# Spectrum product from bf16 halves, normalisation on ScalarE: the combine-and-correlate stage of a two-layer kernel

## The chip, the cores and the metric

One core of one Trainium2 chip runs the whole program in one launch. The metric is the device time of an execution in microseconds; lower is better. The engines are TensorE (PE; PEld is its weight load), VectorE (DVE), ScalarE (ACT), GpSimd (POOL) and SyncE (SP); each works through its own instruction queue in order, and queues wait for one another on semaphores.

## The reference, cut to what matters

Two layers over 128 batches of 128 tokens with 256 channels. Layer 0: masked attention from `x` to `ctx`, then a mixture of 8 experts with a capacity. Layer 1: a correlation attention, then a feed-forward network with ternary weights. Each part adds to `x` through a layer norm and a gate. The stage that is changed takes the experts' output into the residual and makes the mean correlation spectrum of each batch:

```python
comb = jnp.where(kept[:, None], eout[flat], t)      # each token's row of the experts' output
out = (comb * factor[:, None]).reshape(B, S, D)     # its gated sum with x is the new residual
...
q = (queries @ Wq + bq).reshape(B, Lq, H, DK)       # queries: layer norm of the residual
k = (keys @ Wk + bk).reshape(B, Lk, H, DK)          # keys: ctx
qf, kf = jnp.fft.rfft(qt), jnp.fft.rfft(kt)         # along the sequence
c = qf.real * kf.real + 1j * -(qf.imag * kf.imag)
corr = jnp.fft.irfft(c, n=Lq)
mean_value = jnp.mean(corr, axis=(1, 2))            # over heads and channels; top 9 delays follow
```

## The kernel before

The program is a row of stages with a barrier between them: attention, slots of the tokens, dispatch, experts, then `combine_and_correlate`, then `pick_delays`, `delayed_values` and `ternary_ffn`. The residual `xres` stays in SBUF all the time. Only `combine_and_correlate` (line 1284 on) is touched.

It has a preparation and a loop. The preparation folds the query and key weights into one 256x257 matrix `gm` (line 1355 on) and a bias row `brow`. The loop goes over 128 batches; a batch is one tile of 128 tokens by 256 channels. Each engine has its own loop, written out by hand (`quads`: four batches a round; `steps`: pairs); nothing plans the order but the order of the calls and the semaphores. For batch b:

- SP loads the context rows into one of two `cin` buffers (line 1399).
- GpSimd gathers the tokens' rows of the experts' output from DRAM by an indirect DMA, `gather` (line 1409), into one of `AHEAD = 4` buffers `eo`. Its row index is copied by VectorE's `name_row` (line 1496).
- ScalarE's `weigh` (line 1469) scales and shifts the gathered rows to `u`, of which there are two buffers; VectorE's `update` (line 1501) adds that to the residual.
- VectorE takes `stats` (line 1509) and `aggregate` (line 1517) of the new row; GpSimd's `deviation` makes the variance plus epsilon (line 1418) and its power -0.5 (line 1422, `rs`); VectorE's `normalise` (line 1523) writes `xh`.
- TensorE's `spectra` transforms the context (line 1439, fp32) and, transposed, `xh` (line 1446, fp32, two blocks of 128 channels); ScalarE evacuates the first to `cf` (line 1483) and the second to `xfT` (line 1487). There is one `xfT`.
- TensorE's `product` (line 1455, fp32, two blocks, and line 1456, the bias row in bf16) multiplies `xfT` by `gm`; it stands between the two transforms of the next batch. VectorE's `reduce` (line 1531) multiplies it by `cf` and sums, `keep_sum` (line 1536) stores the sum in `spec`.

How far each call runs ahead, in iteration b of its engine's loop:

| engine | order of calls in iteration b |
|---|---|
| GpSimd | deviation(b+1), gather(b+4) |
| ScalarE | weigh(b+2), evacuate cf(b), copy xfT(b) |
| VectorE | name_row(b+4), update(b+1), reduce(b-2), normalise(b), stats(b+1), keep_sum(b-2), aggregate(b+1) |
| TensorE | context transform(b), product(b-1), transform(b) |

Of the kernel before, what the change touches and what calls it, by code (L numbers as in the profile page):

```python
# [15 lines left out]
P = 128  # L16
D = 256
# [1264 lines left out]
def combine_and_correlate(nc, ctx, K):  # L1282
# [12 lines left out]
        return new_signal(nc, K, "e_" + name)  # L1295

    dft = sb("dft", [P, P])
    gm = sb("gm", [P, DC, DX])
    brow = sb("brow", [3, DX], BF16)
    dc = sb("dc", [3, P], BF16)  # L1300
    banks = [psum(f"bank{i}") for i in range(8)]
# [2 lines left out]
    with ExitStack() as prep, nc.Block() as block:  # L1304
# [3 lines left out]
        bk = prep.enter_context(nc.sbuf_tensor("e_bk", [P, DC], F32))  # L1308
        rest = prep.enter_context(nc.sbuf_tensor("e_rest", [1, 3, DX], F32))
        part = prep.enter_context(nc.sbuf_tensor("e_part", [1, 3, DX], BF16))  # L1310
        parts, placed = sem("parts"), sem("parts_placed")

        @block.sync
        def _(sp):
# [32 lines left out]
        @block.vector  # L1347
        def _(dve):
            dve.memset(dc[:, :], 0.0).then_inc(w_ready, 1)
            dve.wait_ge(w_turned, 1)  # L1350
            for i in range(2):
                ins = dve.tensor_copy(wT[:, i].rearrange("p c d -> p (c d)"), banks[i][:, :])
            ins.then_inc(w_ready, 1)
            dve.wait_ge(g_mm, 1)
            for m in range(DC):
                dve.tensor_copy(gm[:, m, 0:D], banks[2 + m][:, 0:D])
                dve.tensor_copy(gm[:, m, D:DX], banks[4 + m][:, 0:1])
            dve.tensor_scalar(rest[:, 0, 0:D], banks[6][0:1, 0:D], float(P), None, ALU.mult)
            dve.tensor_scalar(rest[:, 0, D:DX], banks[7][0:1, 0:1], float(P), None, ALU.mult).then_inc(parts, 1)
            for i in range(3):  # L1360
                dve.wait_ge(parts, 2 * i + 1)
                dve.tensor_copy(part[:, i, :], rest[:, i, :]).then_inc(parts, 1)
                if i < 2:
                    dve.wait_ge(parts, 2 * i + 2)
                    dve.tensor_tensor(rest[:, i + 1, :], rest[:, i, :], part[:, i, :], ALU.subtract
                                      ).then_inc(parts, 1)
            dve.wait_ge(w_ready, 1)
            dve.memset(dc[:, 0:1], 1.0).then_inc(w_ready, 1)
            dve.wait_ge(w_ready, 3)

    AHEAD = 4
    at = sb("at", [P, AHEAD], U32)
# [3 lines left out]
    grow = sb("grow", [P, n])  # L1376
    shift = sb("shift", [P, n])
    xh = sb("xh", [P, 2, D])
    xfT = sb("xfT", [P, DC * P])
    cf = sb("cf", [P, 2, DX])  # L1380
    prod = sb("prod", [P, DX])
    pc = sb("pc", [P, 1])
    st, mv, ve, rs = sb("st", [P, 6]), sb("mv", [P, 2, 2]), sb("ve", [P, 1]), sb("rs", [P, 2])
    xb, cb, gb = banks[0:2], banks[2:4], banks[4:6]
    ctl = [sem("ctx0"), sem("ctx1")]
    got = [sem(f"got{r}") for r in range(AHEAD)]
    ats, factors, us, xs, bn, mvs, ves, rss, xhs = (sem(x) for x in (
        "at", "factors", "u", "x", "bn", "mv", "ve", "rs", "xhat"))
    xfmm, cfmm, xfs, cfs, gmm, prods, ps, preset = (sem(x) for x in (
        "xf_mm", "cf_mm", "xf", "cf", "g_prod", "prod", "p", "preset"))  # L1390

    with nc.Block() as block:

# [8 lines left out]
        @block.gpsimd  # L1402
        def _(pool):
            def gather(b, r):
                pool.wait_ge(ats, b + 1)
                if not first(b, AHEAD):
                    pool.wait_ge(us, b - AHEAD + 1)
                pool.sem_inc(K.passed, 1)
                pool.indirect_dma_start(  # L1409
                    out=eo[:, r, :], out_offset=None, in_=K.eout[:, :],  # L1410
                    in_offset=bass.IndirectOffsetOnAxis(ap=at[:, r:r + 1], axis=0)).then_inc(got[r], 16)

            def deviation(b, p):
                if not first(b, 1):
                    pool.wait_ge(rss, b)
                pool.wait_ge(mvs, b + 1)
                pool.sem_inc(K.passed, 1)
                pool.tensor_scalar(ve[:, :], mv[:, p, 1:2], LN_EPS, 1.0, ALU.add, ALU.mult).then_inc(ves, 1)
                pool.wait_ge(ves, b + 1)
                if not first(b, 2):  # L1420
                    pool.wait_ge(xhs, b - 1)
                pool.tensor_tensor(rs[:, p:p + 1], ve[:, :], K.half[:, :], ALU.pow).then_inc(rss, 1)

            for r in range(AHEAD):
                gather(r, r)
            deviation(0, 0)
            for b, r, h in quads(pool, n):
                if not last(b, n, 1):
                    deviation(b + 1, (r + 1) % 2)
                if not last(b, n, AHEAD):  # L1430
                    gather(b + AHEAD, r)

        @block.tensor
        def _(pe):
            def spectra(b, p, h):
                pe.wait_ge(ctl[p], 16 * h + 16)
                if not first(b, 2):
                    pe.wait_ge(cfs, b - 1)
                pe.matmul(cb[p][:, 0:D], dft[:, :], cin[:, p, :], start=True, stop=True).then_inc(cfmm, 1)
                if not first(b, 1):  # L1440
                    product(b - 1, 1 - p)
                pe.wait_ge(xhs, b + 1)
                if not first(b, 2):
                    pe.wait_ge(xfs, b - 1)
                for c in range(DC):
                    mm = pe.matmul(xb[p][:, c * P:(c + 1) * P], xh[:, p, c * P:(c + 1) * P], dft[:, :],
                                   start=True, stop=True)
                mm.then_inc(xfmm, 1)

            def product(b, p):  # L1450
                pe.wait_ge(xfs, b + 1)
                if not first(b, 2):
                    pe.wait_ge(prods, b - 1)
                for c in range(DC):
                    pe.matmul(gb[p][:, 0:DX], xfT[:, c * P:(c + 1) * P], gm[:, c, :], start=c == 0, stop=False)
                pe.matmul(gb[p][:, 0:DX], dc[:, :], brow[:, :], start=False, stop=True).then_inc(gmm, 1)

            for b, p, h in steps(pe, n):
                spectra(b, p, h)
            product(n - 1, 1)  # L1460

        @block.scalar
        def _(act):
            def weigh(b, r, h):

                act.wait_ge(got[r], 16 * h + 16)
                if not first(b, 2):
                    act.wait_ge(xs, b - 1)
                act.activation(u[:, r % 2, :], eo[:, r, :], ACT.Identity, bias=shift[:, bass.ds(b, 1)],
                               scale=K.wexp[:, bass.ds(b, 1)]).then_inc(us, 1)  # L1470

            act.wait_ge(factors, 2)
            act.wait_ge(preset, 2)
            weigh(0, 0, 0)
            weigh(1, 1, 0)
            for b, r, h in quads(act, n):
                p = r % 2
                if not last(b, n, 2):
                    weigh(b + 2, (r + 2) % AHEAD, h + (r + 2) // AHEAD)
                act.wait_ge(cfmm, b + 1)  # L1480
                if not first(b, 2):
                    act.wait_ge(prods, b - 1)
                act.activation(cf[:, p, 0:D], cb[p][:, 0:D], ACT.Copy).then_inc(cfs, 1)
                act.wait_ge(xfmm, b + 1)
                if not first(b, 1):
                    act.wait_ge(gmm, b)
                act.activation(xfT[:, :], xb[p][:, 0:D], ACT.Copy).then_inc(xfs, 1)

        @block.vector
        def _(dve):  # L1490
# [20 lines left out]
            def aggregate(b, p):  # L1511
                dve.wait_ge(bn, b + 1)
                if not first(b, 2):
                    dve.wait_ge(ves, b - 1)
                    dve.wait_ge(xhs, b - 1)
                dve.sem_inc(K.passed, 1)
                dve.bn_aggr(mv[:, p, :], st[:, :]).then_inc(mvs, 1)

            def normalise(b, p):
                dve.wait_ge(rss, b + 1)  # L1520
                if not first(b, 2):
                    dve.wait_ge(xfmm, b - 1)
                dve.tensor_scalar(xh[:, p, :], row_of(b), mv[:, p, 0:1], rs[:, p:p + 1],
                                  ALU.subtract, ALU.mult).then_inc(xhs, 1)

            def reduce(b, p):
                dve.wait_ge(gmm, b + 1)
# [17 lines left out]
            for r in range(AHEAD):  # L1545
                name_row(r, r)
            dve.wait_ge(factors, 2)
            update(0, 0)
            stats(0)
            aggregate(0, 0)  # L1550
            for b, r, h in quads(dve, n):
                p = r % 2
                if not last(b, n, AHEAD):
                    name_row(b + AHEAD, r)
                if not last(b, n, 1):
                    update(b + 1, 1 - p)
                if not first(b, 2):
                    reduce(b - 2, p)
                normalise(b, p)
                if not last(b, n, 1):  # L1560
                    stats(b + 1)
                if not first(b, 2):
                    keep_sum(b - 2)
                if not last(b, n, 1):
                    aggregate(b + 1, 1 - p)
            for b in (n - 2, n - 1):
                reduce(b, b % 2)
                keep_sum(b)
# [639 lines left out]
```

## Time and profile before

| what | value |
|---|---|
| time, median of 3 runs | 3646.55 us (3646.52 to 3657.11) |
| the profiled execution's own time | 3666.31 us |
| its span | 3664.7 us |
| PE, DVE, ACT, POOL busy in the span | 84%, 65%, 46%, 29% |
| the loop of the stage, first context DMA to last stored sum | 2501.2 to 2828.4 us |

The shares are over the whole span, and the stages differ; the stage of the change is about 9% of it and is read by itself. An instruction's row gives its start and its duration. A gap after "idle before" names what released the engine. A DMA that GpSimd issues has a row on GpSimd for the issue alone; its landing shows as what ended a wait elsewhere. Rows of TensorE and of the other engines overlap at their ends, so a pace is read from start to start.

### The profile page before, as it was taken

How to read it: one execution, taken by the hardware profiler on the slowest of the kernel's cores; microseconds unless marked ns; L12 is line 12 of the kernel's file. 1: busy time of each engine (PE TensorE's matmuls, PEld its weight loads, DVE VectorE, ACT ScalarE, POOL GpSimd, SP SyncE). 2: the span in 40 equal slices, each digit the busy share in tenths (PEclk: the TensorE clock that was granted, in tenths of full speed). 3: DMA queues.
4: the chain of work that ended last, by engine and by line, in shares of the span. 5: the costliest groups of instructions: out<-in, count | busy, mean ns of one | idle time of the engine just before them, and what ended most of it. 6: DMA issues, size and time to landing. Idle time of an engine off the chain costs nothing. (4 is left out here: it accounts for less than half of the span.)

```text
span 3664.7 us, 91872 instructions
## 1 busy us (share of the span) xinstructions
PE 3061.6 (84%) x29146; PEld 2171.3 (59%) x29326; DVE 2371.3 (65%) x5252; ACT 1676.5 (46%) x3317; POOL 1053.6 (29%) x1862
## 2 busy tenths in 40 slices
PE   3888888888888880159999999997998898999998
PEld 2666666666666660036666666664665795565565
DVE  3888888888888878722222222225776337999997
ACT  1444545444544433522222222223554237888886
POOL 2222222212222215731101111005775802333333
PEclk8999999999999985579999999998999999999999
DMA  3444444444444423232223222112332550000001
GB/s 95 115 130 117 125 122 122 124 115 125 121 125 114 128 60 106 98 97 70 59 61 79 70 70 59 47 41 83 107 108 84 131 150 13 29 29 29 23 29 35
DMA packets 342489, 315.15 MB, mean 86 GB/s; under 512 B 127315, under 2 KB 317782, under 8 KB 342358
## 3 DMA queue, kind: packets, MB, share of 16 engines
q1 hardware_dynamic: 305142, 244.18, 25.2%
q0 software_dynamic: 16096, 48.25, 4.2%
q10 hardware_dynamic: 21120, 20.97, 1.8%
q8 instruction: 82, 1.34, 0.2%
q14 instruction: 49, 0.40, 0.0%
HBM read 164.73 MB, written 125.99 MB: 79 GB/s over the span
## 5 line engine op out<-in xcount | busy, mean ns | idle before, releaser
L1215 PE MATMUL d_hb<-d_tT,d_w 128*128 128x512 bf16 x1820 | 454.8, 385 | 145.1 <-DMA d_tT<-parts 107.9
L1273 DVE SCALAR_TENSOR_TENSOR d_hT<-d_hb,d_hT 128x512 bf16<-128x512 f32 x320 | 221.2, 691 | 543.9 <-ACT d_hT L1253 543.9
L1227 PE MATMUL d_yb<-d_w,d_hT 128*128 128x256 bf16 x3840 | 458.4, 273 | 0.0
L1253 ACT ACTIVATE d_hT<-d_hb 128x512 bf16<-128x512 f32 x320 | 191.0, 597 | 550.2 <-PE d_hb L1215 532.7
L1227 PEld LDWEIGHTS d_yb<-d_w,d_hT 128*128 128x128 bf16 x3840 | 375.7, 98 | 94.7
L1215 PEld LDWEIGHTS d_hb<-d_tT,d_w 128*128 128x128 bf16 x1920 | 186.6, 99 | 333.0 <-issue 135.4
L647 ACT ACTIVATE a_pT<-a_st,a_maddT 128x1024 f32<-128x1024 f32 x256 | 285.1, 1114 | 173.4 <-PE a_st L505 173.4
L722 DVE TENSOR_REDUCE a_negm<-a_s 128x8 f32<-128x1024 f32 x256 | 311.7, 1218 | 37.1 <-PE a_s L491 36.7
L1855 PE MATMUL h_bank<-h_wp,h_hT 128*128 128x256 bf16 x2048 | 265.1, 273 | 0.7 <-DVE h_hT L2034 0.7
L1843 PE MATMUL h_bank<-h_xT,h_wf 128*128 128x512 bf16 x945 | 249.6, 381 | 8.2 <-issue 2.9
L1855 PEld LDWEIGHTS h_bank<-h_wp,h_hT 128*128 128x128 bf16 x2048 | 200.3, 98 | 78.1 <-DVE h_hT L2034 1.0
L760 DVE RECIPROCAL a_coT<-a_pv 128x256 f32<-128x256 f32 x128 | 224.9, 1757 | 15.6 <-PE a_pv L550 14.6
L2034 DVE SCALAR_TENSOR_TENSOR h_hT<-h_hf,h_lnw,h_hT 128x512 bf16<-128x512 f32 x256 | 203.7, 805 | 37.8 <-ACT h_hT L1927 37.8
L674 ACT ACTIVATE a_tT<-a_f 128x256 f32<-128x256 f32 x128 | 49.0, 383 | 387.9 <-PE a_f L563 387.9
L461 POOL TENSOR_SCALAR a_ve<-a_mv 128x1 f32<-128x1 f32 x128 | 24.4, 190 | 653.9 <-DVE a_mv L717 653.9
L1409 POOL DMA_INDIRECT e_eo<-eout,e_at x128 | 128.3, 1002 | 264.4 <-DVE e_at L1496 229.5
L491 PE MATMUL a_s<-a_kst,a_qst 49*128 49x128 bf16 x2048 | 107.4, 227 | 106.0 <-DMA a_kst<-mask_rows 94.3
L1195 POOL CAST d_w<-d_staging 128x2048 bf16<-128x2048 f32 x14 | 26.4, 1884 | 582.1 <-PE d_yb L1227 538.2
L1927 ACT ACTIVATE h_hT<-h_hf,h_lnw 128x512 bf16<-128x512 f32 x256 | 184.8, 722 | 15.7 <-PE h_bank L1855 0.8
L505 PE MATMUL a_st<-a_qst,a_kst 51*128 51x128 bf16 x2048 | 109.5, 229 | 87.1 <-DMA a_qst<-a_nm 86.8
L1923 ACT ACTIVATE h_hf<-h_bank 128x512 f32<-128x512 f32 x256 | 150.2, 587 | 61.5 <-PE h_bank L1843 61.3
L546 PE MATMUL a_pv<-a_pT,a_vz 128*32 128x128 f32 x4096 | 172.0, 289 | 0.9 <-ACT a_pT L647 0.9
(292 smaller groups left out, 6625.9 us busy)
## 6 DMA issues: line engine op xcount, KB each, us to landing
stacked<-a_stg SPq DMA_DIRECT2D x384, 128.0 KB, 2.1
a_qst<-stacked SPq DMA_DIRECT2D x128, 192.0 KB
a_kst<-stacked SPq DMA_DIRECT2D x128, 192.0 KB
parts<-a_zeros SPq DMA_DIRECT2D x128, 160.0 KB, 2.5
eout<-d_ys ACTq DMA_DIRECT2D x40, 512.0 KB
xres<-x SPq DMA_DIRECT2D x128, 128.0 KB
a_cin<-ctx SPq DMA_DIRECT2D x128, 128.0 KB
e_cin<-ctx SPq DMA_DIRECT2D x128, 128.0 KB
```

The source lines that it names most:

```text
L546: pe.matmul(pvbank[32 * i:32 * i + 32, u * P:(u + 1) * P], vz[:, buf, h, :], pT[:, u, tt, i, :], start=tt == 0, stop=tt == 1)
L647: act.activation(pT[:, u].rearrange("p t i k -> p (t i k)"), stbank[:, :], ACT.Exp, bias=maddT[:, bass.ds(b, 1)]).then_inc(exps, 1)
L722: dve.tensor_reduce(negm[:, :, u * half:(u + 1) * half], sbank[:, :].rearrange("p (t i k) -> p t i k", t=2, i=half), AX.X, ALU.max, negate ...
L760: dve.reciprocal(coT[:, :], pvbank[:, D:2 * D]).then_inc(rds, 1)
L1215: mm = pe.matmul(bank[:, 0:G], w1[:, ep, wp, c * FF + f * P:c * FF + (f + 1) * P], tT[:, p, tp, c, :], start=k == 0, stop=k == 5)
L1227: mm = pe.matmul(yb[s][:, 0:D], hT[:, f % RING, hp, s * P:(s + 1) * P], w2[:, ep, wp, f * D:(f + 1) * D], start=f == 0 and hp == 0 and wp ...
L1253: act.activation(hT[:, f % RING, 0, :], hb[f % 2][:, 0:G], ACT.Relu).then_inc(hh, 1)
L1273: dve.scalar_tensor_tensor(hT[:, f % RING, 1, :], hb[f % 2][:, 0:G], 0.0, hT[:, f % RING, 0, :], ALU.max, ALU.subtract).then_inc(hl, 1)
L1843: mm = pe.matmul(hb[f % 2][:, :], wf[:, c, f * P:(f + 1) * P], xT[:, p, part, c, :], start=k == 0, stop=k == 3)
L1855: mm = pe.matmul(y_of(p, s), hT[:, f % RH, part, s * P:(s + 1) * P], wp[:, f, :], start=f == 0 and part == 0 and s % 2 == 0, stop=f == FC ...
L1927: act.activation(hT[:, f % RH, 0, :], hf[:, f, :], ACT.Copy, scale=lnw[:, f:f + 1]).then_inc(hh, 1)
L2034: dve.scalar_tensor_tensor(hT[:, f % RH, 1, :], hf[:, f, :], lnw[:, f:f + 1], hT[:, f % RH, 0, :], ALU.mult, ALU.subtract).then_inc(hl, 1)
```

## The change

The product is taken in bf16: the folded matrix `gm` is split in the preparation into a high and a low bf16 half (four more subtractions on VectorE). ScalarE writes the high half of `xfT`, now in two buffers; VectorE's new `low` subtracts it from PSUM and writes the low half. `product` makes three products of halves (high by high, high by low, low by high), each of two blocks, so six bf16 matmuls in place of two in fp32, and it stands after the transform of the next batch. The normalisation moves from VectorE to ScalarE, as scale times row plus shift; GpSimd computes the shift, minus mean times `rs`, in a new step `sh` at the end of `deviation`. Some calls run further ahead:

| engine | order of calls in iteration b |
|---|---|
| GpSimd | deviation(b+2), gather(b+4) |
| ScalarE | weigh(b+3), normalise(b+1), evacuate cf(b), copy high half(b) |
| VectorE | name_row(b+4), update(b+2), reduce(b-2), stats(b+2), keep_sum(b-2), aggregate(b+2), low(b) |
| TensorE | context transform(b), transform(b), product(b-1) |

```diff
-    gm = sb("gm", [P, DC, DX])
+    gm = sb("gm", [P, 2, DC, DX], BF16)
...
-    xfT = sb("xfT", [P, DC * P])
+    xfT = sb("xfT", [P, 2, 2, DC * P], BF16)
...
                 pool.tensor_tensor(rs[:, p:p + 1], ve[:, :], K.half[:, :], ALU.pow).then_inc(rss, 1)
+                pool.wait_ge(rss, b + 1)
+                pool.sem_inc(K.passed, 1)
+                pool.tensor_scalar(sh[:, p:p + 1], mv[:, p, 0:1], rs[:, p:p + 1], -1.0, ALU.mult, ALU.mult
+                                   ).then_inc(shs, 1)
...
             deviation(0, 0)
+            deviation(1, 1)
             for b, r, h in quads(pool, n):
-                if not last(b, n, 1):
-                    deviation(b + 1, (r + 1) % 2)
+                if not last(b, n, 2):
+                    deviation(b + 2, r % 2)
                 if not last(b, n, AHEAD):
                     gather(b + AHEAD, r)
...
-                if not first(b, 1):
-                    product(b - 1, 1 - p)
                 pe.wait_ge(xhs, b + 1)
                 if not first(b, 2):
-                    pe.wait_ge(xfs, b - 1)
+                    pe.wait_ge(xls, b - 1)
...
             def product(b, p):
-                pe.wait_ge(xfs, b + 1)
+                pe.wait_ge(xls, b + 1)
...
-                for c in range(DC):
-                    pe.matmul(gb[p][:, 0:DX], xfT[:, c * P:(c + 1) * P], gm[:, c, :], start=c == 0, stop=False)
+                for xp, gp in ((0, 0), (0, 1), (1, 0)):
+                    for c in range(DC):
+                        pe.matmul(gb[p][:, 0:DX], xfT[:, p, xp, c * P:(c + 1) * P], gm[:, gp, c, :],
+                                  start=c == 0 and xp == 0 and gp == 0, stop=False)
...
                 spectra(b, p, h)
+                if not first(b, 1):
+                    product(b - 1, 1 - p)
...
+            def normalise(b, p):
+                act.wait_ge(shs, b + 1)
+                if not first(b, 2):
+                    act.wait_ge(xfmm, b - 1)
+                act.sem_inc(K.passed, 1)
+                act.activation(xh[:, p, :], K.xres[:, bass.ds(b * D, D)], ACT.Identity, bias=sh[:, p:p + 1],
+                               scale=rs[:, p:p + 1]).then_inc(xhs, 1)
...
-                if not last(b, n, 2):
-                    weigh(b + 2, (r + 2) % AHEAD, h + (r + 2) // AHEAD)
+                if not last(b, n, 3):
+                    weigh(b + 3, (r + 3) % AHEAD, h + (r + 3) // AHEAD)
+                if not last(b, n, 1):
+                    normalise(b + 1, 1 - p)
...
-                act.activation(xfT[:, :], xb[p][:, 0:D], ACT.Copy).then_inc(xfs, 1)
+                act.activation(xfT[:, p, 0, :], xb[p][:, 0:D], ACT.Copy).then_inc(xfs, 1)
...
+            def low(b, p):
+                dve.wait_ge(xfs, b + 1)
+                dve.tensor_tensor(xfT[:, p, 1, :], xb[p][:, 0:D], xfT[:, p, 0, :], ALU.subtract).then_inc(xls, 1)
...
-                if not last(b, n, 1):
-                    update(b + 1, 1 - p)
+                if not last(b, n, 2):
+                    update(b + 2, p)
                 if not first(b, 2):
                     reduce(b - 2, p)
-                normalise(b, p)
-                if not last(b, n, 1):
-                    stats(b + 1)
+                if not last(b, n, 2):
+                    stats(b + 2)
                 if not first(b, 2):
                     keep_sum(b - 2)
-                if not last(b, n, 1):
-                    aggregate(b + 1, 1 - p)
+                if not last(b, n, 2):
+                    aggregate(b + 2, p)
+                low(b, p)
```

## Rows read from the trace of the kernel before

**Rows 1.** Windows: us, busy us (count) PE, PEld, DVE, ACT, POOL; granted clock; DMA share; GB/s
```profile
2480.00:2500.00 20.00, 7.62 (x32) 5.85 (x32) 4.36 (x15) 0.00 (x0) 0.00 (x0) 0.59 0.12 30
2620.00:2670.00 50.00, 49.17 (x224) 30.59 (x224) 38.49 (x163) 25.43 (x61) 36.15 (x61) 1.00 0.39 107
```

**Rows 2.** Waits of the stage, 2520 to 2812 us: total us, times, longest us
```profile
ACT e_xfT L1487 <- PE e_bank L1446: 95.0, 115, 1.3
...
ACT e_u L1469 <- DMA e_eo<-eout,e_at: 48.3, 109, 2.8
...
POOL e_ve L1418 <- DVE e_mv L1517: 26.4, 80, 0.7
```

**Rows 3.** Timeline, one batch, TensorE's ring: start us, us, engine, line, operation [idle before]
```profile
2664.89 1.14 PE L1455 MATMUL e_bank<-e_gm,e_xfT 128*128 128x257 f32 x4
...
2666.17 0.71 PE L1446 MATMUL e_bank<-e_dft,e_xh 128*128 128x128 f32 x4
...
2666.91 0.38 ACT L1487 ACTIVATE e_xfT<-e_bank 128x256 f32<-128x256 f32 x1 [0.68 <-PE e_bank L1446]
...
2667.35 1.14 PE L1455 MATMUL e_bank<-e_gm,e_xfT 128*128 128x257 f32 x4
```

**Rows 4.** Timeline, the same stretch: the gather, GpSimd, ScalarE and VectorE, in order of time
```profile
2664.29 0.99 POOL L1409 DMA_INDIRECT e_eo<-eout,e_at  x1 [0.29 <-POOL e_rs L1422]
...
2665.76 0.15 DVE L1496 COPY e_at<-read 128x1 uint32 x1 [0.35 <-issue]
...
2667.26 0.42 DVE L1509 BATCH_NORM_STATS2 e_st<-xres 128x6 f32 x1
...
2667.80 0.60 ACT L1469 ACTIVATE e_u<-e_eo,e_shift,wexp 128x256 f32<-128x256 f32 x1 [0.50 <-DMA e_eo<-eout,e_at]
2667.86 0.18 DVE L1517 BATCH_NORM_AGGREGATE e_mv<-e_st 128x2 f32<-128x6 f32 x1
2667.99 0.15 DVE L1496 COPY e_at<-read 128x1 uint32 x1
2668.24 0.19 POOL L1418 TENSOR_SCALAR e_ve<-e_mv 128x1 f32<-128x1 f32 x1 [0.53 <-DVE e_mv L1517]
2668.30 0.36 ACT L1483 ACTIVATE e_cf<-e_bank 128x256 f32<-128x256 f32 x1
...
2668.52 0.56 POOL L1422 TENSOR_TENSOR e_rs<-e_ve,half 128x1 f32<-128x1 f32 x1
2668.57 0.48 DVE L1501 SCALAR_TENSOR_TENSOR xres<-xres,e_grow,e_u 128x256 f32 x1 [0.42 <-ACT e_u L1469]
...
2668.97 0.42 DVE L1531 CUSTOM_DVE_ANT_0 e_prod<-e_bank,e_cf 128x257 f32<-128x257 f32 x1
...
2669.31 0.41 DVE L1523 TENSOR_SCALAR e_xh<-xres,e_mv,e_rs 128x256 f32 x1
2669.36 1.00 POOL L1409 DMA_INDIRECT e_eo<-eout,e_at  x1 [0.29 <-POOL e_rs L1422]
...
2672.60 0.60 ACT L1469 ACTIVATE e_u<-e_eo,e_shift,wexp 128x256 f32<-128x256 f32 x1 [0.37 <-DMA e_eo<-eout,e_at]
```

**Rows 5.** Groups by line and shape, whole span: busy us, mean ns | idle before
```profile
L1855 PE MATMUL h_bank<-h_wp,h_hT 128*128 128x256 bf16 x2048 | 265.1, 273 | 0.7 <-DVE h_hT L2034 0.7
...
L1074 DVE TENSOR_TENSOR c_halves<-c_t,c_halves 128x256 bf16<-128x256 f32 x128 | 54.6, 426 | 23.1 <-ACT c_halves L1004 20.4
...
L668 ACT ACTIVATE a_xhat<-xres,a_sh,a_rs 128x256 f32 x116 | 69.5, 599 | 0.0
...
L456 POOL TENSOR_SCALAR a_sh<-a_mv,a_rs 128x1 f32<-128x1 f32 x128 | 33.9, 265 | 27.0 <-POOL a_rs L453 27.0
```

**Rows 6.** Timeline, start of the stage: first gather and the first weigh
```profile
2502.93 1.04 POOL L1409 DMA_INDIRECT e_eo<-eout,e_at  x1 [229.53 <-DVE e_at L1496]
...
2505.78 0.60 ACT L1469 ACTIVATE e_u<-e_eo,e_shift,wexp 128x256 f32<-128x256 f32 x1 [29.00 <-DMA e_eo<-eout,e_at]
```

**Rows 7.** One line's instructions, 1483: count, ns min/median/max, first and last start us
```profile
L1483 ACT ACTIVATE e_cf<-e_bank x128: 360/363/386, 2509.1 to 2824.0; 128x256 f32<-128x256 f32 x128
```

More of the change, by code:

```diff
@@ L1310, in combine_and_correlate @@
         part = prep.enter_context(nc.sbuf_tensor("e_part", [1, 3, DX], BF16))
-        parts, placed = sem("parts"), sem("parts_placed")
+        parts, placed, g_high = sem("parts"), sem("parts_placed"), sem("g_high")
         @block.sync
@@ L1355, in _ @@
             for m in range(DC):
-                dve.tensor_copy(gm[:, m, 0:D], banks[2 + m][:, 0:D])
-                dve.tensor_copy(gm[:, m, D:DX], banks[4 + m][:, 0:1])
+                dve.tensor_copy(gm[:, 0, m, 0:D], banks[2 + m][:, 0:D]).then_inc(g_high, 1)
+                dve.tensor_copy(gm[:, 0, m, D:DX], banks[4 + m][:, 0:1]).then_inc(g_high, 1)
+            dve.wait_ge(g_high, 4)
+            for m in range(DC):
+                dve.tensor_tensor(gm[:, 1, m, 0:D], banks[2 + m][:, 0:D], gm[:, 0, m, 0:D], ALU.subtract
+                                  ).then_inc(w_ready, 1)
+                dve.tensor_tensor(gm[:, 1, m, D:DX], banks[4 + m][:, 0:1], gm[:, 0, m, D:DX], ALU.subtract
+                                  ).then_inc(w_ready, 1)
             dve.tensor_scalar(rest[:, 0, 0:D], banks[6][0:1, 0:D], float(P), None, ALU.mult)
@@ L1368, in _ @@
             dve.memset(dc[:, 0:1], 1.0).then_inc(w_ready, 1)
-            dve.wait_ge(w_ready, 3)
+            dve.wait_ge(w_ready, 7)
     AHEAD = 4
@@ L1382, in combine_and_correlate @@
     pc = sb("pc", [P, 1])
-    st, mv, ve, rs = sb("st", [P, 6]), sb("mv", [P, 2, 2]), sb("ve", [P, 1]), sb("rs", [P, 2])
+    st, mv, ve = sb("st", [P, 6]), sb("mv", [P, 2, 2]), sb("ve", [P, 1])
+    rs, sh = sb("rs", [P, 2]), sb("sh", [P, 2])
     xb, cb, gb = banks[0:2], banks[2:4], banks[4:6]
@@ L1386, in combine_and_correlate @@
     got = [sem(f"got{r}") for r in range(AHEAD)]
[L1387 to L1390, printed above, removed]
+    ats, factors, us, xs, bn, mvs, ves, rss, shs, xhs = (sem(x) for x in (
+        "at", "factors", "u", "x", "bn", "mv", "ve", "rs", "sh", "xhat"))
+    xfmm, cfmm, xfs, xls, cfs, gmm, prods, ps, preset = (sem(x) for x in (
+        "xf_mm", "cf_mm", "xf_high", "xf_low", "cf", "g_prod", "prod", "p", "preset"))
     with nc.Block() as block:
@@ L1470, in weigh @@
                                scale=K.wexp[:, bass.ds(b, 1)]).then_inc(us, 1)
+            def normalise(b, p):
[5 more added lines that the diff above has]
+                               scale=rs[:, p:p + 1]).then_inc(xhs, 1)
             act.wait_ge(factors, 2)
             act.wait_ge(preset, 2)
-            weigh(0, 0, 0)
-            weigh(1, 1, 0)
+            for r in range(3):
+                weigh(r, r, 0)
+            normalise(0, 0)
             for b, r, h in quads(act, n):
                 p = r % 2
-                if not last(b, n, 2):
-                    weigh(b + 2, (r + 2) % AHEAD, h + (r + 2) // AHEAD)
+                if not last(b, n, 3):
+                    weigh(b + 3, (r + 3) % AHEAD, h + (r + 3) // AHEAD)
+                if not last(b, n, 1):
+                    normalise(b + 1, 1 - p)
                 act.wait_ge(cfmm, b + 1)
@@ L1484, in _ @@
                 act.wait_ge(xfmm, b + 1)
-                if not first(b, 1):
-                    act.wait_ge(gmm, b)
-                act.activation(xfT[:, :], xb[p][:, 0:D], ACT.Copy).then_inc(xfs, 1)
+                if not first(b, 2):
+                    act.wait_ge(gmm, b - 1)
+                act.activation(xfT[:, p, 0, :], xb[p][:, 0:D], ACT.Copy).then_inc(xfs, 1)
         @block.vector
@@ L1513, in aggregate @@
                 if not first(b, 2):
-                    dve.wait_ge(ves, b - 1)
-                    dve.wait_ge(xhs, b - 1)
+                    dve.wait_ge(shs, b - 1)
                 dve.sem_inc(K.passed, 1)
                 dve.bn_aggr(mv[:, p, :], st[:, :]).then_inc(mvs, 1)
[L1519 to L1524, printed above, removed]
+            def low(b, p):
+                dve.wait_ge(xfs, b + 1)
+                dve.tensor_tensor(xfT[:, p, 1, :], xb[p][:, 0:D], xfT[:, p, 0, :], ALU.subtract).then_inc(xls, 1)
             def reduce(b, p):
@@ L1547, in _ @@
             dve.wait_ge(factors, 2)
-            update(0, 0)
-            stats(0)
-            aggregate(0, 0)
+            for r in range(2):
+                update(r, r)
+                stats(r)
+                aggregate(r, r)
             for b, r, h in quads(dve, n):
```

## The prediction

> **What bounds the kernel now.** The change touches one stage, combine-and-correlate, so I read that stage alone. In its middle TensorE is busy in 49.17 of 50 us, VectorE in 38.49, GpSimd in 36.15 and ScalarE in 25.43, at a granted clock of 1.00, the 2.4 GHz level [rows 1]. Such shares don't yet say which order sets the pace, so I went to the waits: the longest is that of the copy of the spectrum (`xfT`) for its matmuls, 115 times, 95.0 us [rows 2]. The timeline of one batch closes the ring that this wait belongs to: product at 2664.89, transform at 2666.17 (1.28 us later), copy at 2666.91 (0.74 later), next product at 2667.35 (0.44 later): 2.46 us [rows 3]. There is one `xfT`, so product(b) stands between copy(b) and transform(b+1). Over the stage the evacuations of the context spectrum (line 1483) start from 2509.1 to 2824.0, 128 of them: 314.9/127 = 2.48 us for a batch, one longer stall included [rows 7].
>
> But the other engines run only a little ahead. ScalarE's `weigh` waits 109 times for a gathered row, GpSimd's `deviation` 80 times for the aggregate [rows 2]. These waits are links of a second ring, and the change moves its links; that is the main step.
>
> **The product on TensorE.** Removed: two fp32 matmuls (four records), with their bias matmul 1.28 us from product to transform [rows 3]. Added: six bf16 ones. The nearest row is 128x256 bf16, mean 273 ns with the pipeline's latency in it, 265.1 us busy for 2048, so 0.13 us each [rows 5]. Six make 0.78, the bias matmul 0.13 more, together some 0.9: TensorE gains 0.37 us a batch. With two `xfT` buffers and the product placed after the next transform the ring of rows 3 opens too. Left is TensorE's own work, below 2.46 us, so TensorE no longer sets the pace if anything else needs longer.
>
> **VectorE and ScalarE.** VectorE loses the normalisation (0.33 us from 2668.97+0.34 to the next statistics; the instruction is 0.41 [rows 4]) and gets `low`, one subtraction from PSUM to bf16; the nearest row, 128x256 to bf16, has 426 ns [rows 5]. So nothing is won there. ScalarE gets the normalisation as an Identity with scale and bias; the same form stands in the attention stage at 599 ns [rows 5]. ScalarE's batch is then 0.60+0.60+0.36+0.38 = 1.9 us, below its pace: by busy time this costs nothing. In the preparation four subtractions are added on VectorE, two wide ones at 0.43 and two of one column at about 0.15 [rows 4, 5]: 1.2 us, once.
>
> **GpSimd.** It gets `sh`. The same instruction in the attention stage takes 265 ns after 27.0/128 = 0.21 us of waiting for the power before it [rows 5]. GpSimd's batch without waits on others: gather 1.00, 0.20 to 0.32 to the variance step (an estimate: the hop of 0.20 from VectorE, and a little over the gaps of 0.28 around it), 0.28 to the power, 0.56, then 0.21+0.27 for `sh`, 0.28 to the next gather [rows 4, 5]: 2.8 to 2.9 us. That is already more than 2.46.
>
> **The ring through the gather, and what the moved calls do to it.** GpSimd's queue goes deviation, gather, deviation, gather. Before, iteration b holds deviation(b+1), then gather(b+4): the gather stands behind the deviation of a batch three older than its own. The change runs the deviations two ahead, deviation(b+2), but leaves the gathers four ahead. Gather(b+4) now stands behind deviation(b+2), two batches apart. Deviation(b+2) needs aggregate(b+2), that needs update(b+2), that needs weigh(b+2), and that needs gather(b+2). So the ring gather(b+2) to gather(b+4) has two batches in it where it had three.
>
> It also gets longer. In ScalarE's iteration b-1 the order is weigh(b+2), normalise(b), evacuate(b-1), copy(b-1). VectorE closes its iteration with low(b-1), which waits for copy(b-1), and only then comes update(b+2). So between weigh(b+2) and update(b+2), now 0.17 us apart, stand three more ScalarE instructions and `low`. What queues behind the wait in `low` is everything of VectorE's next iteration.
>
> The ring once around, start to start, from aggregate's end, from [rows 4] where nothing else is named:
> - to the variance step 0.20, to the power 0.28, the power 0.56, to `sh` and through it 0.21+0.27 [rows 5], to the gather 0.28: 1.80.
> - from the gather's start to the start of the `weigh` that uses it. The gather at 2664.29 and the weigh at 2667.80 are both the 67th of their line, 3.51 us; the gather at 2669.36 (the 69th) has its weigh at 2672.60, 3.24 us. In the quiet start of the stage the first pair is 2502.93 and 2505.78, 2.85 us [rows 6]. In the changed stage batches are rarer, so load lies between; I take 3.10, ends 2.85 and 3.51.
> - ScalarE: weigh to next 0.50, normalise the same (same form), evacuation 0.36 less the overlap of 0.10 = 0.26, copy 0.38 [rows 3]: 1.64.
> - VectorE: hop from ScalarE 0.17, `low` 0.43 [rows 5], name 0.10 with its overlap, 0.10 to the update (estimate: the hop above is its upper end, 0 the lower), update 0.40, reduce 0.34, statistics to aggregate 0.60, aggregate 0.18: 2.32.
> - Every fourth batch VectorE idles 0.35 us before naming a row, where it otherwise overlaps by 0.05; that lies in every second round of one of the two interleaved rings, which share the engines: 0.20 a round.
>
> Sum 1.80+3.10+1.64+2.32+0.20 = 9.06 us for two batches, 4.53 us a batch. By the ends of the gather alone it is 4.41 and 4.74. The twenty hops are each read to about 0.03 us, another 0.3 us a batch at worst.
>
> The gather's row shows 1.00 us on GpSimd, and its data is used 1.9 to 2.5 us after that row ends [rows 4, 6]. The Trainium skill, "DMA: Bandwidth & Descriptors", section on the anatomy of a SWDGE DMA, puts one such DMA at 2.0 us plus its bytes over 436 GB/s, which for 128x256 f32 is an estimate of 2.30 us. Counted from the gather's start that would make the ring 8.26 us and the batch 4.13, about 51 us less in all; the rows, 2.85 and up, speak for the longer price.
>
> **The sum.** 127 steps at 4.53 are 575.3 us against 314.9: +260.4. The preparation adds 1.2. The tail from the last evacuation changes by about a microsecond either way: 0. Together +262 us. Of the profiled execution, 3666.3 us, that makes 3928; the runs shown have a median of 3646.55, 20 us less than the profiled one, and the difference carries over as it is: 3909 us.
>
> TensorE will work about 1.9 of 4.5 us, and where it was as idle as that the granted clock was 0.59, that is mostly the 1.2 GHz level (2480 to 2500, 7.62 of 20 us busy [rows 1]). Even with all its work doubled, 3.8 us, TensorE stays under 4.53, and transform(b) has a whole batch between normalise(b) and copy(b): I cost that at nothing; if the cover failed, it would be part of 0.7 us a batch.
>
> **The rivals.**
> 1. *GpSimd's own queue sets the pace* (the gathers are early enough, the ring slack). 2.85 us a batch: (2.85-2.48)x127 = +47, 3694 us. For it: 2.8 us follows without any reading of order. Against: gathers behind deviations are in the code, and in the kernel before `weigh` already waits 109 times for a gather that had three batches.
> 2. *The two-batch ring without the detour* (weigh to update direct, copy and `low` off it, because ScalarE and VectorE get far enough ahead). The ring is 9.06 less normalise, evacuation, copy, `low`, the name and its step, 0.50+0.26+0.38+0.43+0.20 and 0.20 for the loop head = 7.1, 3.55 a batch: +136, 3783 us. Against: the queues are in order, and weigh(b+2) comes right ahead of copy(b-1) in ScalarE's.
> 3. *Faster.* TensorE was the fullest engine of the stage; relieved, the stage falls to the next, GpSimd, whose `sh` would fit into its waits for VectorE (26.4 us of them [rows 2], 0.22 a batch) and cost nothing: 1.00+0.20+0.28+0.56+0.28 = 2.32 us, (2.32-2.48)x127 = -20, 3626 us. It decides if the ring were under 4.64 us for two batches; from the gather's start to its use alone it takes 2.85 or more of that. The Trainium skill, "Perfetto Trace Analysis", section on the most-contended engine, says to improve the engine with the highest occupancy first; by that rule this change goes the right way.
>
> **How the numbers follow.** The two-batch ring with its detour 0.82, GpSimd's queue 0.07, the shorter ring 0.07, faster 0.03, and 0.01 that the changes cancel. The forecast is the first, 3909 us. Its own bounds are 4.41 to 4.74 a batch, 3894 to 3936; with the hops' reading error I make it 3862 to 3955, which holds about 8 in 10, since the rivals lie below. A measurement tells about 0.3%, 11 us, from no change: faster 0.03, same 0.01, slower 0.96.
>
> **What the profile after would show.** Right: the evacuations (line 1483 before) spread over some 575 us; the largest waits of the stage are `weigh` for the gather's DMA (over 2 us a batch), `low` or the update for ScalarE, the variance step for the aggregate, and the last three follow each other in the timeline; no engine is busy for much over 60% of it; GpSimd under 65%. Gather to weigh between 2.8 and 3.5 us. If instead GpSimd is full, rival 1 holds; if VectorE's update starts 0.17 us after its `weigh`, rival 2. The forecast is wrong if the gather's landing shrinks under 2 us or if a queue order is other than I read it.

## The result and the profile after

The changed kernel takes 3902.21 us (median of 4, 3897.55 to 3908.92), the kernel before 3651.83 (median of 4, taken beside it and earlier): 1.0685 times as long, 95% interval 1.0664 to 1.0705, or 250 us more. The forecast was 3909.

The profiled execution takes 3908.92 us, 242.6 more than that of before. The evacuations of the context spectrum, one for a batch, are line 1508 now. One line's instructions, count, ns min/median/max, first and last start:

```profile
L1508 ACT ACTIVATE e_cf<-e_bank x128: 357/361/385, 2506.2 to 3068.9; 128x256 f32<-128x256 f32 x128
```

They spread over 3068.9-2506.2 = 562.7 us, 4.43 a batch, where [rows 7] has 314.9, 2.48 a batch: +247.8 us. Before the first of them the changed kernel is 2.9 us earlier, after the last 2.3 us shorter, which is the rest of the 242.6. So the whole loss lies in this loop, and every batch has its part in it.

The waits of the loop, us in total, times, longest:

```profile
ACT e_u L1483 <- DMA e_eo<-eout,e_at: 310.1, 99, 5.0
DVE e_xfT L1545 <- ACT e_xfT L1512: 290.4, 119, 4.7
PEld e_bank L1456 <- ACT e_xh L1491: 167.5, 78, 4.3
...
POOL e_ve L1425 <- DVE e_mv L1541: 94.1, 32, 3.4
```

The longest wait in [rows 2] was that of the copy for TensorE. It is gone from the list. In its place ScalarE's `weigh` waits 3.1 us at a time for gathered rows (48.3 us in [rows 2]), and behind it stand `low`, the transform and the variance step. The windows (busy us and count of PE, PEld, DVE, ACT, POOL, granted clock, DMA share, GB/s) show no full engine:

```profile
2600.00:2650.00 50.00, 37.61 (x147) 23.87 (x148) 21.27 (x92) 19.43 (x48) 22.39 (x44) 0.69 0.20 58
2700.00:2750.00 50.00, 35.98 (x154) 23.46 (x152) 21.88 (x95) 17.94 (x45) 22.34 (x44) 0.73 0.19 55
```

TensorE was busy 49.17 of 50 us in [rows 1], GpSimd 36.15; now it is 36 to 38 and 22. The granted clock fell from 1.00 to 0.69 to 0.73, between the 1.2 and the 2.4 GHz level, after TensorE had lost its back-to-back work; that stretches TensorE's rows, but none of them lies on the ring that follows.

The timeline of one round of the ring, start, duration, engine, line:

```profile
2743.77 0.60 ACT L1483 ACTIVATE e_u<-e_eo,e_shift,wexp 128x256 f32<-128x256 f32 x1 [4.55 <-DMA e_eo<-eout,e_at]
...
2744.28 0.58 ACT L1491 ACTIVATE e_xh<-xres,e_sh,e_rs 128x256 f32 x1
2744.77 0.36 ACT L1508 ACTIVATE e_cf<-e_bank 128x256 f32<-128x256 f32 x1
...
2745.03 0.37 ACT L1512 ACTIVATE e_xfT<-e_bank 128x256 bf16<-128x256 f32 x1
2745.43 0.42 DVE L1545 TENSOR_TENSOR e_xfT<-e_bank,e_xfT 128x256 bf16<-128x256 f32 x1 [4.26 <-ACT e_xfT L1512]
2745.77 0.14 DVE L1521 COPY e_at<-read 128x1 uint32 x1
2745.83 0.48 DVE L1526 SCALAR_TENSOR_TENSOR xres<-xres,e_grow,e_u 128x256 f32 x1
...
2746.23 0.42 DVE L1552 CUSTOM_DVE_ANT_0 e_prod<-e_bank,e_cf 128x257 f32<-128x257 f32 x1
...
2746.57 0.42 DVE L1534 BATCH_NORM_STATS2 e_st<-xres 128x6 f32 x1
...
2747.17 0.18 DVE L1541 BATCH_NORM_AGGREGATE e_mv<-e_st 128x2 f32<-128x6 f32 x1
...
2747.54 0.18 POOL L1425 TENSOR_SCALAR e_ve<-e_mv 128x1 f32<-128x1 f32 x1 [2.71 <-issue]
...
2747.81 0.56 POOL L1429 TENSOR_TENSOR e_rs<-e_ve,half 128x1 f32<-128x1 f32 x1
...
2748.59 0.26 POOL L1432 TENSOR_SCALAR e_sh<-e_mv,e_rs 128x1 f32<-128x1 f32 x1 [0.21 <-POOL e_rs L1429]
...
2749.43 1.03 POOL L1416 DMA_INDIRECT e_eo<-eout,e_at  x1 [0.58 <-DVE e_at L1521]
...
2752.44 0.60 ACT L1483 ACTIVATE e_u<-e_eo,e_shift,wexp 128x256 f32<-128x256 f32 x1 [4.05 <-DMA e_eo<-eout,e_at]
```

Read it from `weigh` to `weigh`, 2743.77 to 2752.44: three more ScalarE instructions (1.63 us to the copy's end), `low` 0.03 us later, name, update, reduce, statistics, aggregate (1.95 to its end at 2747.35), the variance step, power, shift and the gather's start (2.08), and 3.01 us until the gathered rows are used. That is 8.67 us, and it is two batches: the weigh between them, at 2746.76, belongs to the other of two interleaved rings. The mean over the batches 10 to 117 is 9.00. In every second round of the ring shown VectorE's loop end comes on top: in the round from 2752.44, `weigh` to update takes 2.57 us in place of 2.06. In the other ring the variance step at times stands behind a gather in GpSimd's queue, up to 0.78 us after the aggregate in place of 0.19. The last ten batches are quicker, 3.63 us each, so the mean over all 127 steps is 4.43 a batch.

### The profile page after: what moved, and what is told of

Its sections match the earlier page's. It is cut to its first block and busy times, and to the rows that moved or that the text cites. A ratio compares the mean times of both kernels' runs of the same rounds, so it can differ in the third digit from the quotient of the medians.

```text
span 3907.3 us, 92887 instructions
## 1 busy us (share of the span) xinstructions
PE 3171.8 (81%) x29582; PEld 2234.2 (57%) x29582; DVE 2365.8 (61%) x5256; ACT 1724.6 (44%) x3445; POOL 1086.0 (28%) x1990
## 5 line engine op out<-in xcount | busy, mean ns | idle before, releaser
L1215 PE MATMUL d_hb<-d_tT,d_w 128*128 128x512 bf16 x1920 | 467.3, 384 | 140.6 <-DMA d_tT<-parts 109.0
L1865 PE MATMUL h_bank<-h_xT,h_wf 128*128 128x512 bf16 x1024 | 264.7, 382 | 1.4 <-DVE h_xT L2052 1.4
L1483 ACT ACTIVATE e_u<-e_eo,e_shift,wexp 128x256 f32<-128x256 f32 x128 | 76.7, 599 | 387.4 <-DMA e_eo<-eout,e_at 359.5
L1456 PE MATMUL e_bank<-e_dft,e_xh 128*128 128x128 f32 x512 | 125.7, 390 | 140.3 <-ACT e_xh L1491 140.0
L1545 DVE TENSOR_TENSOR e_xfT<-e_bank,e_xfT 128x256 bf16<-128x256 f32 x128 | 54.4, 425 | 305.2 <-ACT e_xfT L1512 305.1
L1456 PEld LDWEIGHTS e_bank<-e_dft,e_xh 128*128 128x128 f32 x512 | 108.5, 280 | 187.7 <-ACT e_xh L1491 179.9
```

The lines of the kernel that those rows point to most:

```text
L1215: mm = pe.matmul(bank[:, 0:G], w1[:, ep, wp, c * FF + f * P:c * FF + (f + 1) * P], tT[:, p, tp, c, :], start=k == 0, stop=k == 5)
L1865: mm = pe.matmul(hb[f % 2][:, :], wf[:, c, f * P:(f + 1) * P], xT[:, p, part, c, :], start=k == 0, stop=k == 3)
```

## The experiments

The theory: a ring of two batches through gather, `weigh`, `low`, the aggregate and the deviation sets the pace, because deviations moved ahead of gathers and `low` sits before the update. The rivals: GpSimd's own queue, a shorter ring without the detour, and TensorE's relief. A batch's pace below is always the spread of the context evacuations over 127, in the one execution of a run that was profiled; the time ahead of it is the median of the run's executions.

**1. The gather ahead of the deviation.**

```diff
             for b, r, h in quads(pool, n):
-                if not last(b, n, 2):
-                    deviation(b + 2, r % 2)
                 if not last(b, n, AHEAD):
                     gather(b + AHEAD, r)
+                if not last(b, n, 2):
+                    deviation(b + 2, r % 2)
```

> The changed kernel with one edit: GpSimd issues gather(b+4) ahead of deviation(b+2) in each iteration, so a gather stands behind a deviation three batches older, not two. Ring theory: the ring of about 9.0 us (profile of the changed kernel) now spans three batches, 3.0 us a batch; GpSimd's own queue (gather 1.04, 0.2, 0.27, 0.56, 0.48, 0.3 to 0.6) floors it at 2.9 to 3.1. From 4.43 a batch that is about -175 us, some 3727 us. Rival, GpSimd's queue or the engines' work sets the pace: same instructions, no change, 3902 us.

```profile
L1508 ACT ACTIVATE e_cf<-e_bank x128: 358/362/386, 2503.4 to 2908.3; 128x256 f32<-128x256 f32 x128
```

3733.89 us, ratio to before 1.0228 (1.0195 to 1.026); 404.9/127 = 3.19 a batch. Two calls exchanged, nothing else, and 168 of the 250 us are gone: the order of gather and deviation carries most of the loss. What is left is not the ring over three batches, which would take 9.0/3 = 3.0, but GpSimd's own queue. In this run's trace the variance step starts 0.07 us after the gather ahead of it in all of the batches 10 to 117, so it waits for no aggregate any more; run 6 has that queue at 3.11, and run 5, which loosens the ring further, takes the same time as this run.

**2. `low` one iteration later.**

```diff
-                low(b, p)
+                if not first(b, 1):
+                    low(b - 1, 1 - p)
+            low(n - 1, (n - 1) % 2)
```

> The changed kernel with one edit: VectorE runs low(b-1) in place of low(b) at the end of iteration b, so that the update no longer stands behind ScalarE's normalise, evacuation and copy. Ring theory with the detour: of 9.0 us about 1.4 go (weigh to update 0.77 instead of 2.1), 3.8 us a batch, about -80 us, 3821 us. Rival, the ring never went through low: no change, 3902 us.

```profile
L1508 ACT ACTIVATE e_cf<-e_bank x128: 359/362/386, 2489.5 to 2969.0; 128x256 f32<-128x256 f32 x128
```

3810.34 us, ratio 1.0454 (1.0419 to 1.0489), 3.78 a batch. The detour through normalise, evacuation, copy and `low` was in the ring and cost 92 us of the 250.

**3. The kernel before with a shorter lead.**

```diff
-            for r in range(AHEAD):
+            for r in range(3):
                 gather(r, r)
...
-                if not last(b, n, AHEAD):
-                    gather(b + AHEAD, r)
+                if not last(b, n, 3):
+                    gather(b + 3, (r + 3) % AHEAD)
```

> The kernel before with one edit: gathers run three batches ahead, not four; nothing else of the change is in it. Ring theory: the ring of some 7.2 us (1.35 on GpSimd, 3.2 from the gather to its use, 0.77 to the update, 1.89 to the aggregate) now spans two batches, 3.6 us a batch against 2.48, about +142 us, 3794 us. Rival, three batches of 2.48 us are ample for a gather that lands in about 3 us: no change, 3652 us.

```profile
L1483 ACT ACTIVATE e_cf<-e_bank x128: 360/363/385, 2482.3 to 2925.5; 128x256 f32<-128x256 f32 x128
```

3769.43 us, ratio 1.0346 (1.0314 to 1.0377), 3.49 a batch: the same loss of a batch in the ring, without any other part of the change, makes the kernel before 1.0 us a batch slower. The expectation had 3.6; the gather to its use was 3.0 here, not 3.2.

**4. The shift twice.**

```diff
-                pool.tensor_scalar(sh[:, p:p + 1], mv[:, p, 0:1], rs[:, p:p + 1], -1.0, ALU.mult, ALU.mult
-                                   ).then_inc(shs, 1)
+                pool.tensor_scalar(sh2[:, p:p + 1], mv[:, p, 0:1], rs[:, p:p + 1], -1.0, ALU.mult, ALU.mult
+                                   ).then_inc(sh2s, 1)
+                pool.wait_ge(sh2s, b + 1)
+                pool.sem_inc(K.passed, 1)
+                pool.tensor_scalar(sh[:, p:p + 1], mv[:, p, 0:1], rs[:, p:p + 1], -1.0, ALU.mult, ALU.mult
+                                   ).then_inc(shs, 1)
```

> The changed kernel with the shift computed twice on GpSimd, one after the other (0.21 wait and 0.27 each). Ring theory: 0.48 us more in a ring of two batches, +0.24 a batch, about +30 us, 3932 us. Rival, GpSimd's queue is full: +0.48 a batch, +61 us, 3963 us. Rival, GpSimd is not on the path: no change, 3902 us.

```profile
L1513 ACT ACTIVATE e_cf<-e_bank x128: 358/362/386, 2503.9 to 3099.9; 128x256 f32<-128x256 f32 x128
```

3932.34 us, ratio 1.0773 (1.0742 to 1.0805), 4.69 a batch: 0.26 more, half of the 0.48 that a second shift adds to GpSimd's work. Half is what a ring of two batches charges; a full queue would charge all of it.

**5 and 6. What is left when the ring is slack.** Both edits of 1 and 2 together; and, on the changed kernel alone, row names and gathers six batches ahead:

```diff
                 if not last(b, n, 2):
                     deviation(b + 2, r % 2)
-                if not last(b, n, AHEAD):
-                    gather(b + AHEAD, r)
+                if not last(b, n, AHEAD + 2):
+                    gather(b + AHEAD + 2, (r + 2) % AHEAD)
...
-                if not last(b, n, AHEAD):
-                    name_row(b + AHEAD, r)
                 if not last(b, n, 2):
                     update(b + 2, p)
+                if not last(b, n, AHEAD + 2):
+                    name_row(b + AHEAD + 2, (r + 2) % AHEAD)
```

> The changed kernel with both edits: gather(b+4) ahead of deviation(b+2), and low(b-1) in place of low(b). Ring theory: 7.6 us over three batches, 2.5 a batch, so the ring no longer sets the pace and GpSimd's queue does, 0.58+1.04+0.2+0.27+0.56+0.48 = 3.1 a batch by the rows of the changed kernel: some 3735 us, hardly better than with the gather first alone (3734 us). If GpSimd's queue had no part, 2.5 a batch, 3658 us.

> The changed kernel with gathers and their row names six batches ahead in place of four (four buffers as before; the name is taken after the update). Order on GpSimd is as in the change. Ring theory: the ring spans four batches, 2.25 a batch, and GpSimd's queue, 3.1 a batch, sets the pace: some 3735 us, which would be the price of the first rival. If GpSimd's queue had no part, 2.3 a batch, 3630 us; if the lead of the gather is not the cause, no change, 3902 us.

3733.71 us (ratio 1.0247, 1.0204 to 1.0289) and 3724.63 (1.0212, 1.0173 to 1.0251), 3.09 and 3.06 a batch: two ways to loosen the ring end at one price. GpSimd's timeline with gathers six ahead shows whose it is:

```profile
2703.17 1.04 POOL L1427 DMA_INDIRECT e_eo<-eout,e_at  x1 [0.58 <-DVE e_mv L1553]
2704.28 0.18 POOL L1436 TENSOR_SCALAR e_ve<-e_mv 128x1 f32<-128x1 f32 x1
2704.54 0.68 POOL L1440 TENSOR_TENSOR e_rs<-e_ve,half 128x1 f32<-128x1 f32 x1
2705.44 0.27 POOL L1443 TENSOR_SCALAR e_sh<-e_mv,e_rs 128x1 f32<-128x1 f32 x1 [0.21 <-POOL e_rs L1440]
2706.28 1.04 POOL L1427 DMA_INDIRECT e_eo<-eout,e_at  x1 [0.58 <-DVE e_mv L1553]
```

From gather to gather 3.11 us, and nothing in it but 1.04 of issue, the three steps of the deviation and the gaps between them. So the change would lose some 80 us on GpSimd even with an ample lead. That is rival 1, and it was second in the queue, not absent.

**7 and 8. GpSimd relieved.** On the run with gathers six ahead: `low` late as in 2, and the shift computed on VectorE; then the variance plus epsilon on VectorE too.

```diff
+                dve.tensor_scalar(sh[:, p:p + 1], mv[:, p, 0:1], rs[:, p:p + 1], -1.0, ALU.mult, ALU.mult
+                                  ).then_inc(shs, 1)
...
+                dve.tensor_scalar(ve[:, p:p + 1], mv[:, p, 1:2], LN_EPS, 1.0, ALU.add, ALU.mult).then_inc(ves, 1)
```

> As the run with gathers six ahead, with low(b-1) in place of low(b), and the shift computed on VectorE (0.13 us there). GpSimd is left with gather, variance and power, as in the kernel before: 1.04+0.2+0.27+0.56+0.28 = 2.35 a batch; VectorE has 2.2. Theory (GpSimd's queue is the next bound): 2.35 to 2.45 a batch, 3630 to 3645 us, level with the kernel before or a little faster. If something else holds it near 3.1, 3735 us.

> As the run with the shift on VectorE, with the variance plus epsilon on VectorE too, so that GpSimd does the power and the gather alone: 1.04+0.2+0.56+0.28 = 2.1 a batch. VectorE then has some 2.2 to 2.3 with its loop ends. Theory: VectorE sets the pace, 2.3 a batch, 23 us faster than before, some 3623 us. If GpSimd's gather can't follow the power that closely, 2.4 or more, 3635 us and up.

3682.68 us (1.0112, 1.0056 to 1.0169) and 3665.3 (1.0054, 1.0034 to 1.0075), 2.70 and 2.62 a batch. Both expectations missed by some 40 us: GpSimd was no longer the bound, but VectorE's busy time was not it either. In run 7 the shift on VectorE waits for GpSimd's power, 55 times and 28.0 us between 2600 and 2750. That closes a ring of one batch through both engines, from aggregate to aggregate (2700.20 to 2702.79, 2.59 us); the shift itself took 0.21 us there, not 0.13. The timeline of run 8 shows another ring:

```profile
2701.53 0.39 DVE L1561 TENSOR_TENSOR e_xfT<-e_bank,e_xfT 128x256 bf16<-128x256 f32 x1
...
2701.98 0.84 PE L1469 MATMUL e_bank<-e_gm,e_xfT 128*128 128x257 bf16 x6 [0.66 <-DVE e_xfT L1561]
...
2702.76 0.28 PE L1471 MATMUL e_bank<-e_brow,e_dc 3*128 3x257 bf16 x1
...
2703.08 0.43 DVE L1568 CUSTOM_DVE_ANT_0 e_prod<-e_bank,e_cf 128x257 f32<-128x257 f32 x1 [0.34 <-PE e_bank L1471]
...
2703.43 0.42 DVE L1537 BATCH_NORM_STATS2 e_st<-xres 128x6 f32 x1
...
2704.03 0.18 DVE L1544 BATCH_NORM_AGGREGATE e_mv<-e_st 128x2 f32<-128x6 f32 x1
2704.12 0.39 DVE L1561 TENSOR_TENSOR e_xfT<-e_bank,e_xfT 128x256 bf16<-128x256 f32 x1
```

`low` at 2701.53 releases the product, its bias matmul ends at 2703.04, the reduce starts at 2703.08, and `low` of the next batch stands at 2704.12 behind statistics and aggregate: 2.59 us, a ring of one batch, made by moving `low` late.

**9. A shorter product alone.** On the kernel before:

```diff
-    gm = sb("gm", [P, DC, DX])
+    gm = sb("gm", [P, DC, DX], BF16)
...
-    xfT = sb("xfT", [P, DC * P])
+    xfT = sb("xfT", [P, DC * P], BF16)
```

> The kernel before with the matrix gm and xfT held in bf16, everything else as it was. It leaves the low halves of the product out, so it prices a shorter product alone: three bf16 matmuls in place of two in fp32 and one in bf16. TensorE's ring of 2.46 us falls by about 0.85. Theory: the next bounds are close behind, GpSimd's queue 2.35 and the gather's ring of 7.2 us over three batches, 2.4; so 2.4 a batch and some 10 us, 3637 us. If the product were worth its full time, 1.6 a batch, 3535 us.

3639.1 us, ratio 0.9963 (0.9947 to 0.9979), 2.43 a batch. The product is shorter, and the kernel gained only 0.05 a batch. `weigh` now waits for gathered rows in every batch (63 times, 74.2 us between 2600 and 2750), and the variance step follows the gather ahead of it after 0.23 us in the mean: the gather's ring and GpSimd's queue were that close, as the sum of the expectation had them. So much a shorter product alone was worth in the old order. The run leaves the low halves of the product out, so it does not price rival 3 as a whole.

**10. The product part of the change alone.** The bf16 halves, two `xfT` buffers, `low` and the moved product on the kernel before; normalisation and leads as they were there:

```diff
-                if not first(b, 1):
-                    product(b - 1, 1 - p)
...
                 spectra(b, p, h)
+                if not first(b, 1):
+                    product(b - 1, 1 - p)
...
                 if not last(b, n, 1):
                     aggregate(b + 1, 1 - p)
+                low(b, p)
```

> The kernel before with the product part of the change alone (bf16 halves, three products, two xfT buffers, low at the end of VectorE's iteration, product after the next transform); normalisation, deviations and their leads as before. Theory: low(b) puts VectorE into TensorE's ring: normalise to transform 0.46, to copy 0.74, copy 0.38, low 0.35, name, update and reduce 0.95: 2.9 us in a ring of one batch, some 50 us slower than before, 3697 us. If TensorE's gain counted, 2.35 to 2.4 a batch, 3635 us.

3703.6 us, ratio 1.0136 (1.0112 to 1.0161), 2.89 a batch, as summed. Alone, in its old order, the product part loses too: `low` ties VectorE into the ring that it was to open. Between 2600 and 2750 `low` waits for ScalarE's copy 53 times (27.8 us) and the transform for VectorE's normalisation 52 times (54.0 us).

**11. The order mended.** On the kernel of run 8, `low(b-1)` opens VectorE's iteration, the shift stands after the sum is stored, and ScalarE normalises after its two copies:

```diff
+                if not first(b, 1):
+                    low(b - 1, 1 - p)
                 if not last(b, n, 2):
                     update(b + 2, p)
...
                 if not last(b, n, 2):
                     aggregate(b + 2, p)
-                if not first(b, 1):
-                    low(b - 1, 1 - p)
...
-                if not last(b, n, 1):
-                    normalise(b + 1, 1 - p)
                 act.wait_ge(cfmm, b + 1)
...
                 act.activation(xfT[:, p, 0, :], xb[p][:, 0:D], ACT.Copy).then_inc(xfs, 1)
+                if not last(b, n, 1):
+                    normalise(b + 1, 1 - p)
```

> As the run with the power alone on GpSimd, with three calls moved: low(b-1) opens VectorE's iteration, the shift stands after the sums, and ScalarE normalises after its two copies. In that run a ring of one batch (low, product 1.1, reduce, statistics, aggregate, low: 2.6 us) set the pace by its rows; the new order gives the product a whole batch. Theory: VectorE's own queue is left, 2.2 to 2.4 a batch, 3612 to 3637 us. If that ring was not the bound, 2.6, 3665 us.

```profile
L1509 ACT ACTIVATE e_cf<-e_bank x128: 359/384/386, 2493.0 to 2779.7; 128x256 f32<-128x256 f32 x128
```

3619.74 us, ratio 0.9905 (0.988 to 0.993): faster than both kernels, 2.26 a batch. VectorE's timeline of one batch, from `low` to `low`:

```profile
2650.12 0.41 DVE L1561 TENSOR_TENSOR e_xfT<-e_bank,e_xfT 128x256 bf16<-128x256 f32 x1
2650.45 0.47 DVE L1529 SCALAR_TENSOR_TENSOR xres<-xres,e_grow,e_u 128x256 f32 x1
...
2650.91 0.42 DVE L1568 CUSTOM_DVE_ANT_0 e_prod<-e_bank,e_cf 128x257 f32<-128x257 f32 x1
...
2651.25 0.42 DVE L1537 BATCH_NORM_STATS2 e_st<-xres 128x6 f32 x1
...
2652.20 0.15 DVE L1551 TENSOR_SCALAR e_ve<-e_mv 128x1 f32<-128x1 f32 x1 [0.18 <-DVE e_mv L1544]
2652.28 0.41 DVE L1561 TENSOR_TENSOR e_xfT<-e_bank,e_xfT 128x256 bf16<-128x256 f32 x1
```

2.16 us with hardly a gap (0.18 ahead of the variance step, for the aggregate); every fourth batch has its loop end more. The bound is VectorE's own queue now: between 2600 and 2750 it waits for another engine once. TensorE's rows fill 48.42 of 50 us from 2600 on, but TensorE waits for `xh` 66 times (29.9 us between 2600 and 2750). The bf16 product, the normalisation on ScalarE and the shift are all still in the kernel. `low` stands in the order where the change had it, between an aggregate and the next update, as the end of one iteration is the head of the next. What is different is around it: the gathers lead by six, ScalarE copies before it normalises, and GpSimd is left with power and gather. `low` waits for ScalarE no more; which of these moves is worth how much was not tried one by one.

## Why the prediction held, and where its terms were off

**The pace and its cause.** 4.53 a batch was forecast for the 127 steps, 4.43 measured, +260.4 against +247.8 us in the loop. The 1.2 us of the preparation can't be told from the 2.9 us that the whole execution was ahead there. Run 1 shows that the order of gather and deviation carries the loss, run 4 that two batches share the ring, run 2 its detour, and run 3 the same loss without the rest of the change.

**The terms of the ring.** The sum was 9.06 for two batches, the mean 9.00, but not every term was right:

| term | forecast us | the round above, us |
|---|---|---|
| aggregate's end to the gather's start | 1.80 | 2.08 |
| gather to its use | 3.10 | 3.01 |
| ScalarE, weigh to the copy's end | 1.64 | 1.63 |
| VectorE, copy's end to the aggregate's end | 2.32 | 1.95 |

Two terms were mis-sized and nearly cancelled, so that the sum came this close is in part luck. The 0.20 for loop ends is not in this round; a loop end costs 0.51 in every second round of this ring. On GpSimd the gap from the last step of the deviation to the gather was taken from [rows 4] as 0.28; it is 0.58 behind the shift. On VectorE the hop from ScalarE to `low` was taken as 0.17, that of the update; it is 0.03, and name and its step cost 0.40 with `low`, not 0.63.

**Gather to use.** The bounds of 2.85 and 3.51 held: the batches 10 to 117 of this kernel have 2.91 to 3.37, and 3.01 lies near the quiet end. The reason given, that batches are rarer, is not borne out: the rows land 2.8 us after the issue (median) at 2.89 us a batch in run 10, and 3.1 us after it at 3.19 a batch in run 1. What sets the landing stays open. (The prediction's "1.9 to 2.5 us after that row ends" begins at 1.8 by its own rows, 2503.97 to 2505.78.) By the rule of the Trainium skill ("DMA: Bandwidth & Descriptors", the anatomy of a SWDGE DMA), counted from the gather's start, 2.30 us had been the estimate. The trace does not agree with that count: 1.98 us pass after the row of the issue has ended, which is near the fixed part of that rule by itself.

**The product, `low` and the shift.** `low` takes 425 ns (426 forecast), the shift 264 (265), the normalisation 0.58 (0.60), six bf16 matmuls at the full clock 0.84 from first start to last end (run 8; 0.78 forecast). The step "TensorE no longer sets the pace" held, and "nothing is won on VectorE" too.

**The clock.** It fell, to 0.69 to 0.73, and TensorE's rows grew, so that it is busy 72 to 75% of the windows; the sign named in the prediction, no engine much over 60%, did not come there. The cost of nothing held: the ring's terms in the table have no TensorE in them.

**The rivals.** Rival 1 was priced at 3694 us; with the ring slack it is 3725 to 3734, as the same gap ahead of the gather was read too short there. Rival 2's 3.55 a batch is 3.78 in run 2, mostly for the same reason. Rival 3's gain is 0.37% where a shorter product is all that changes (run 9). Relieving TensorE, whose matmul rows fill 98% of the window in [rows 1], did help there, by as much as the next limits allowed, which lay within 0.1 us of its ring. The rule of the Trainium skill ("Perfetto Trace Analysis", the most-contended engine) is to optimize the engine with the highest occupancy first, but for TensorE it has the headroom judged by MFU, the share of its peak FLOPs that a kernel uses, and by the busy share of the weight loads. In [rows 1] the weight loads fill 30.59 of 50 us, less than VectorE's 38.49 and GpSimd's 36.15. By that share the rule does not point to TensorE; the prediction read it by the matmuls' busy share.

## What to carry to other kernels

When calls in several in-order queues are moved ahead by different amounts, write down each ring through the queues, its length in time and the batches it spans; the quotient is the pace, and a lead lost on one queue (four ahead against two instead of one) can cost more than any instruction. A step that shortens the fullest engine pays only down to the next ring, so look for that one before paying for it with a wait elsewhere. A new wait in an in-order queue holds up all that stands behind it, so look for the ring that it falls into. The same `low` cost 92 us while its wait lay in a ring of two batches (run 2), made a ring of one batch when it ran an iteration later (run 8), and stood in its first place again without a wait when the calls around it had been moved (run 11).

## What was not expected of the hardware

A gather seldom starts sooner than some 0.84 us after the start of the instruction ahead of it on GpSimd (the median is 0.85 in the kernel before and 0.84 in the changed one, the least 0.76): behind the power of 0.56 us the gap is 0.28 (2668.52 to 2669.36 in [rows 4]), behind the shift of 0.26 it is 0.58 (2748.59 to 2749.43 above, 2705.44 to 2706.28 with gathers six ahead). So a short instruction put before it costs more than its own time: GpSimd's batch grew to 3.11 us, where 2.8 to 2.9 was forecast. What takes that time in the queue was not tried.
